# GpSimd forms the attention's reciprocal roots by powers, the weighting uses 64-token stationary tiles, and the keys go ahead of the output

### What does this kernel compute?

```python
WS, OWS, PAD, HEADS, DH = 8, 12, 2, 6, 16
def _layernorm(x, axis=-1, eps=1e-5):
    m = jnp.mean(x, axis=axis, keepdims=True)
    v = jnp.var(x, axis=axis, keepdims=True)
    return (x - m) / jnp.sqrt(v + eps)
...
# windowed attention of layer 0
qkv = jnp.einsum('oc,bchw->bohw', qkv_w, x) + qkv_b[None, :, None, None]
qs, ks, vs = jnp.split(qkv, 3, axis=1)
ks = unfold_windows(ks, nh, nw)     # 12 x 12 keys for each window of 8 x 8
vs = unfold_windows(vs, nh, nw)
qs, ks, vs = map(split_heads, (qs, ks, vs))
qs = qs * SCALE
attn = jnp.einsum('bqd,bkd->bqk', qs, ks)
attn = attn + rel_pos_emb(qs, rel_height, rel_width)
attn = jax.nn.softmax(attn, axis=-1)
out = jnp.einsum('bqk,bkd->bqd', attn, vs)
...
out = jnp.einsum('oc,bchw->bohw', proj_w, out) + proj_b[None, :, None, None]
...
# feed-forward part, with values rounded to a 5-bit exponent and 2-bit mantissa ahead of each product
h = jax.nn.relu(_qlinear(x, W1, b1))
y = _qlinear(h, W2, b2)
```

### What does the change do?

- The chain of ten VectorE operations for the roots at tile 4 (all_roots) is gone. GpSimd forms the same roots, with one addition of the epsilon and one power (exponent -0.5) of 128 x 17 elements for the input norm and the stream norm (roots_of), and the same two with 128 x 8 elements for the norm ahead of the feed-forward part (root_of_z). The semaphore of the roots is split in two.
- On GpSimd the roots stand behind the gather and the halo copy of the strip and ahead of its two normalisations. At the end of the first pass two of VectorE's statistics functions move ahead of ffn_apply.
- In weigh the stationary tiles of the probabilities are 64 tokens wide instead of 32: for each tile of the strip 2 matmuls in place of 4 on the rest of the keys, and 12 in place of 24 on the first 128 keys. Operands and sums are the same.
- At tile 0 TensorE makes the keys of strip n+1 (parts 0 and 1) ahead of the feed-forward output of strip n-2 instead of behind it. ScalarE stores part 0 of the keys ahead of that output and part 1 behind it.

```diff
@@ -223,7 +223,7 @@
         bn6_z = sb("bn6_z", [128, TILES, 6])
         z8c = sb("z8c", [128, TILES, C], F8)
         z8ct = sb("z8ct", [C, 2, 512], F8)
-        power = sb("power", [128, TILES])
+        power = sb("power", [128, AT_F])
         h16c = sb("h16c", [128, 4, 512], F16)
         h8c = sb("h8c", [128, NK, 2, 512], F8)
         y16c = sb("y16c", [128, 2, 4, C], F16)
@@ -345,8 +345,8 @@
         proj_ready = signal("proj_ready", 2)
         res_loaded = semaphore("res_loaded")
         ln1_bn = signal("ln1_bn", 2)
-        newton = signal("newton", 8)
-        root = signal("root", 1)
+        root = signal("root", 2)
+        root_z = signal("root_z", 2)
         xn2_ready = signal("xn2_ready", 1)
         xn2_summed = signal("xn2_summed", 2)
         pool_ready = signal("pool_ready", 1)
@@ -779,18 +779,18 @@
                     pe.wait_ge(v_loaded[1], n * V_LOADS + V_LOADS)
                 pe.wait_ge(exp_ready.sem, exp_ready.at(n, 2 * p + 2))
                 at = (p % 4) * NH * VC
-                for part in range(4):
-                    tok_ = slice(32 * part, 32 * part + 32)
+                for half in range(2):
+                    tok_ = slice(64 * half, 64 * half + 64)
                     mm(pv[tok_, at:at + NH * VC], probs[0:C, p % 2, NH, tok_],
-                       vrest[:, 2 * p + part // 2, :, :].rearrange("p i d -> p (i d)"),
-                       start=True, stop=False, skip_group_check=True, tile_position=(0, 32 * part))
+                       vrest[:, 2 * p + half, :, :].rearrange("p i d -> p (i d)"),
+                       start=True, stop=False, skip_group_check=True, tile_position=(0, 64 * half))
                 for i in range(NH):
-                    for part in range(4):
-                        tok_ = slice(32 * part, 32 * part + 32)
+                    for half in range(2):
+                        tok_ = slice(64 * half, 64 * half + 64)
                         last = mm(pv[tok_, at + i * VC:at + (i + 1) * VC],
-                                  probs[:, p % 2, i, tok_], vmain[:, 2 * p + part // 2, i, :],
+                                  probs[:, p % 2, i, tok_], vmain[:, 2 * p + half, i, :],
                                   start=False, stop=True, skip_group_check=True,
-                                  tile_position=(0, 32 * part))
+                                  tile_position=(0, 64 * half))
                 last.then_inc(pv_ready.sem, 1)
 
             def flip_heads(n, b, again=True):
@@ -850,13 +850,13 @@
                             weigh(n - 1, TILES - 1)
 
                     if p == 0:
+                        if ahead:
+                            make_keys(n + 1, 0)
+                            make_keys(n + 1, 1)
                         if b2:
                             pe.wait_ge(exp_ready.sem, exp_ready.at(n, 2))
                             output(n - 2, 0)
                             output(n - 2, 1)
-                        if ahead:
-                            make_keys(n + 1, 0)
-                            make_keys(n + 1, 1)
                     if p == 1:
                         if ahead:
                             make_keys(n + 1, 2)
@@ -1273,11 +1273,12 @@
                         store_x(n + 2, 1)
                     exponents(n, p, on)
                     if p == 0:
+                        if ahead:
+                            store_keys(n + 1, 0)
                         if b2:
                             output(n - 2, 0)
                             output(n - 2, 1)
                         if ahead:
-                            store_keys(n + 1, 0)
                             store_keys(n + 1, 1)
                     if p == 1:
                         if ahead:
@@ -1625,27 +1626,6 @@
                 dve.sem_inc(gate, 1)
                 for r in range(2):
                     gather_rows(V, xt, xr, xn, r).then_inc(xt_first, 1)
-
-            def all_roots(step, first, count, f=None, x=None, m=None):
-
-                if f is not None:
-                    dve.wait_ge(ffn_bn.sem, ffn_bn.at(f, 4))
-                    dve.sem_inc(gate, 1)
-                if x is not None:
-                    dve.wait_ge(x_bn.sem, x_bn.at(x, 2))
-                    dve.sem_inc(gate, 1)
-                if m is not None:
-                    dve.wait_ge(ln1_bn.sem, ln1_bn.at(m, 2))
-                    dve.sem_inc(gate, 1)
-                    dve.wait_ge(xn2_ready.sem, xn2_ready.at(m, 0))
-                    dve.sem_inc(gate, 1)
-                last = V.tensor_scalar(rs_v[:, AT_X:AT_F], mv_xs[:, :, 1], 1e-6, None, ALU.add)
-                if first + count > AT_F:
-                    last = V.tensor_scalar(rs_v[:, AT_F:AT_Z], mv_fz[:, 0:TILES, 1], 1e-5, None, ALU.add)
-                last.then_inc(newton.sem, 1)
-                dve.wait_ge(newton.sem, newton.at(step, 1))
-                rsqrt(roots, step, 128, count, newton, 1,
-                      [(0, count, rs_y[:, first:first + count], root)], first)
 
             def normalise(n, b, slot=None, summed=None):
 
@@ -1705,15 +1685,12 @@
                     if p == 3 and b1:
                         residual(n - 1, 1, 1 - par)
                         ffn_stats(n - 1, 1, 1 - par)
-                    if p == 4:
-                        all_roots(n, 0, AT_Z, f=n - 1 if b1 else None,
-                                  x=n + 2 if on.x2 else None, m=n - 2 if b2 else None)
-                        if b1:
-                            ffn_apply(n - 1, 0, 1 - par, n)
+                    if p == 4 and b1:
+                        ffn_apply(n - 1, 0, 1 - par)
                     if p == 5:
                         normalise(n, 0)
                         if b1:
-                            ffn_apply(n - 1, 1, 1 - par, n)
+                            ffn_apply(n - 1, 1, 1 - par)
                     if p in (6, 7) and b1:
                         hidden(n - 1, 2 * p - 12)
                         hidden(n - 1, 2 * p - 11)
@@ -1729,18 +1706,15 @@
                 output(N - 2, 0)
                 residual(N - 1, 1, 1)
                 ffn_stats(N - 1, 1, 1)
-                all_roots(N, 0, AT_Z, f=N - 1)
-                ffn_apply(N - 1, 0, 1, N)
-                ffn_apply(N - 1, 1, 1, N)
                 next_stats(N - 2)
                 stream_stats(N - 2)
-                all_roots(N + 1, 0, AT_F, m=N - 2)
+                ffn_apply(N - 1, 0, 1)
+                ffn_apply(N - 1, 1, 1)
                 for i in range(2 * NK):
                     hidden(N - 1, i)
                 output(N - 1, 1)
                 next_stats(N - 1)
                 stream_stats(N - 1)
-                all_roots(N + 2, 0, AT_F, m=N - 1)
                 normalise_last()
                 dve.wait_ge(pool_ready.sem, pool_ready.at(N - 1, 1))
                 V.tensor_copy(pool_parts[:, STRIPS - 2:STRIPS, :], pv[0:PROW, SUMS:SUMS + 4].rearrange(
@@ -1758,10 +1732,10 @@
                     last = V.bn_aggr(mv_fz[:, t, :], bn6[:, t, :])
                 last.then_inc(ffn_bn.sem, 1)
 
-            def ffn_apply(n, u, par, step):
+            def ffn_apply(n, u, par):
 
                 if u == 0:
-                    dve.wait_ge(root.sem, root.at(step, 1))
+                    dve.wait_ge(root_z.sem, root_z.at(n, 2))
                     dve.wait_ge(zt_flip.sem, zt_flip.at(n, 0))
                     dve.sem_inc(gate, 1)
                 for t in range(4 * u, 4 * u + 4):
@@ -1813,7 +1787,7 @@
             def normalise_last():
 
                 n = N - 1
-                dve.wait_ge(root.sem, root.at(n + 3, 1))
+                dve.wait_ge(root.sem, root.at(n + 2, 2))
                 dve.sem_inc(gate, 1)
                 dve.wait_ge(pool_ready.sem, pool_ready.at(n, 0))
                 dve.sem_inc(gate, 1)
@@ -2079,9 +2053,33 @@
                 P.memset(power[:, :], -0.5)
                 pool.wait_ge(setup_dve, 1)
 
+            def roots_of(step, x=None, m=None):
+
+                if x is not None:
+                    pool.wait_ge(x_bn.sem, x_bn.at(x, 2))
+                    pool.sem_inc(gate, 1)
+                if m is not None:
+                    pool.wait_ge(ln1_bn.sem, ln1_bn.at(m, 2))
+                    pool.sem_inc(gate, 1)
+                P.tensor_scalar(rs_v[:, AT_X:AT_F], mv_xs[:, :, 1], 1e-6, 1.0, ALU.add, ALU.mult
+                                ).then_inc(root.sem, 1)
+                pool.wait_ge(root.sem, root.at(step, 1))
+                P.tensor_tensor(rs_y[:, AT_X:AT_F], rs_v[:, AT_X:AT_F], power[:, :], ALU.pow
+                                ).then_inc(root.sem, 1)
+
+            def root_of_z(f):
+
+                pool.wait_ge(ffn_bn.sem, ffn_bn.at(f, 4))
+                pool.sem_inc(gate, 1)
+                P.tensor_scalar(rs_v[:, AT_F:AT_Z], mv_fz[:, 0:TILES, 1], 1e-5, 1.0, ALU.add, ALU.mult
+                                ).then_inc(root_z.sem, 1)
+                pool.wait_ge(root_z.sem, root_z.at(f, 1))
```

(20 more changed lines are left out.)

### What did one profiled run look like?

One profiled execution on the slowest core, in us unless ns is written; L12 is line 12 of the kernel. 1 busy time (PEld: TensorE's weight loads), 2 busy tenths in 40 slices (PEclk: granted clock), 3 DMA queues, 4 the chain that ended last, 5 costly groups with the idle time before them and its releaser, 6 DMA issues.

```text
span 1051.5 us, 49027 instructions; the slowest of 8 cores (1023.4 to 1051.5 us)
## 1 busy us (share of the span) xinstructions
PE 868.0 (83%) x20469; PEld 680.3 (65%) x20469; DVE 760.3 (72%) x2548; ACT 556.7 (53%) x1119; POOL 390.3 (37%) x626
## 2 busy tenths in 40 slices
PE   4798988989879998889889998898886895667664
PEld 3476767777767777777677776777775884334333
DVE  5544768677776867768786786876777596899993
ACT  2333453646546463645646455463553572578776
POOL 1212233442525254242634425352022000377776
PEclk9779999999998999999999999999996996778765
DMA  8534424345252535344243352423208020022211
GB/s 226 97 64 65 83 55 82 64 91 106 52 110 50 99 67 91 89 69 111 50 111 77 78 115 46 103 48 94 69 29 272 31 92 2 1 90 92 83 69 61
DMA packets 113572, 86.33 MB, mean 82 GB/s; under 512 B 88754, under 2 KB 98802, under 8 KB 113130
## 3 DMA queue, kind: packets, MB, share of 16 engines
q1 hardware_dynamic: 113354, 83.20, 35.5%
HBM read 46.77 MB, written 26.43 MB: 70 GB/s over the span
## 4 chain that ended last, share of the span: by engine, by line
PE 60%; DVE 18%; issue 11%; ACT 5%; SPq 3%; DMA 2%; POOL 1%; ACTq 0%; DVEq 0%; POOLq 0%
PE scores_x L745 9%; PE flipped L764 8%; PE bank L724 7%; PE pv L790 4%; PE pv L784 3%; PE misc L817 3%; PE bank L693 3%; SPq L440 3%; PE bank L702 3%; PE bank L727 3%; DVE z8c L1939 2%; PE flipped L943 2%; DVE z L1939 2%; PE bank L682 2%; PE flipped L954 2%
## 5 line engine op out<-in xcount | busy, mean ns | idle before, releaser
L1679 DVE TENSOR_REDUCE maxes<-scores_x 128x6 f32<-128x864 f32 x128 | 133.5, 1043 | 63.9 <-PE scores_x L745 63.7
L2087 POOL TENSOR_SCALAR x_new<-x_new,mv_xs,rs_y 120x96 f32<-120x96 f32 x126 | 86.2, 699 | 249.2 <-DVE rs_y L1537 249.2
L745 PE MATMUL scores_x<-keys,queries 64*64 64x144 f32 x3072 | 131.6, 298 | 23.5 <-DVE shifted L1687 11.6
L1261 ACT ACTIVATE probs<-flipped 128x512 f32<-128x512 f32 x128 | 76.7, 600 | 110.6 <-PE flipped L767 109.7
L724 PE MATMUL bank<-xt,wq 97*32 97x64 f32 x3072 | 120.5, 230 | 17.4 <-issue 10.5
L764 PE MATMUL flipped<-ident,shifted 128*128 128x128 f32 x768 | 130.1, 288 | 1.5 <-issue 1.4
L727 PE MATMUL bank<-xr,wq 97*32 97x64 f32 x3072 | 121.6, 230 | 11.6 <-issue 11.3
L745 PEld LDWEIGHTS scores_x<-keys,queries 64*64 64x64 f32 x3072 | 94.8, 136 | 49.1 <-issue 43.3
L1258 ACT ACTIVATE probs<-flipped 128x384 f32<-128x384 f32 x128 | 62.4, 488 | 114.6 <-PE flipped L764 109.0
L724 PEld LDWEIGHTS bank<-xt,wq 97*32 97x32 f32 x3072 | 99.6, 116 | 34.8 <-issue 33.7
L1687 DVE TENSOR_TENSOR shifted<-scores_x,maxes 128x768 f32<-128x768 f32 x128 | 121.3, 948 | 0.0
(11 more groups left out here) (241 smaller groups left out, 1895.6 us busy)
## 6 DMA issues: line engine op xcount, KB each, us to landing
vmain<-v_kept SPq DMA_DIRECT2D x96, 102.0 KB, 2.4
v_kept<-v_new SPq DMA_DIRECT2D x17, 430.3 KB
x_new<-x_dram SPq DMA_DIRECT2D x16, 409.2 KB, 4.0
xn_kept<-xn SPq DMA_DIRECT2D x16, 388.0 KB, 3.5
x_tok<-tok_dram SPq DMA_DIRECT2D x16, 384.0 KB, 3.7
x_kept<-x SPq DMA_DIRECT2D x16, 384.0 KB
keys<-kst SPq DMA_DIRECT2D x96, 53.2 KB
queries<-xn_kept SPq DMA_DIRECT2D x13, 388.0 KB, 4.9
```

What stands on the lines that cost most here:

```text
L745: last = mm(score[e][64 * j:64 * j + 64, g * NKEY:(g + 1) * NKEY], queries[64 * e:64 * e + 64, par, g, w, :], keys[64 * e:64 * e + 64, g, ...
L1261: run(probs[:, p % 2, NG:NH + 1, :].rearrange("p i n -> p (i n)"), flipped[:, 1, :], ACT.Exp).then_inc(exp_ready.sem, 1)
L1679: V.tensor_reduce(maxes[:, p % 2, :, :], sc, AX.X, ALU.max).then_inc(max_ready.sem, 1)
L2087: last = P.tensor_scalar(x_new[:, t, 0:C], x_new[:, t, 0:C], mv_xs[0:XP, t, 0:1], rs_y[0:XP, AT_X + t:AT_X + t + 1], ALU.subtract, ALU.mult)
```

### What were the times without the change?

| what | value |
| --- | --- |
| time, median of 3 | 1049.15 us (1047.81 to 1058.58) |
| the profiled execution's own time | 1053.84 us |
| its span, on the slowest core (the cores lie at 1023.4 to 1051.5) | 1051.5 us |
| busy over the span: TensorE, its weight loads, VectorE, ScalarE, GpSimd | 83%, 65%, 72%, 53%, 37% |
| stretch of 450 to 500 us: TensorE, VectorE, ScalarE, GpSimd busy | 44.61, 38.01, 25.93, 18.78 us |
| the same stretch, granted TensorE clock | 1.00 |
| ScalarE's evacuation L1332 on the chain of waits, in one strip and in the next | at 432.65 us and at 477.47 us |
| the roots on VectorE on the chain of waits, L1642 to the last L1537 | from 453.81 us to 455.86 us |
| VectorE on the chain of waits at tiles 3 to 5 of a strip | from 449.94 us to 459.34 us |
| share of the chain of waits: TensorE, VectorE, issue, ScalarE, GpSimd | 60%, 18%, 11%, 5%, 1% |

### What did the forecast say?

The prediction took the strips as the bound, 44.8 us each with about 4.8 us of TensorE idle; its terms summed to 2.8 us per strip, 39 us over 14 strips, less about 2 us and a little, giving 1016 us, range 990 to 1042.

### Faster or slower?

Faster: a run takes 4.1% less time than it did.

| | before | after |
| --- | --- | --- |
| median of the runs on one chip | 1051.78 us | 1008.58 us (1002.54 to 1016.72) |
| ratio | | 0.9588, 95% interval 0.9492 to 0.9684 |
| span of the profiled core | 1051.5 us | 1010.2 us |

The change makes the kernel faster by 4.1%, 43 us. The forecast was 1016 us, with a range of 990 to 1042 us.

The account below looks back on a forecast made before the run.

Parts of the forecast that it names:

- largest term: Weighting, each tile: 28 matmuls instead of 56 save an estimated 0.15 us of 0.80 us, 1.2 us per strip of eight tiles.
- the term for the roots: VectorE's chain at tile 4: moving it to GpSimd removes 2.05 us of VectorE's stream, taken as 0.7 us per strip.
- that for the keys: Tile 0: key products put ahead of the output fill TensorE's 0.90 us wait for ScalarE's exponents, 0.9 us per strip.
- strongest rival: Weighting and roots: each weighting grows 0.2 us, VectorE waits for GpSimd, other gains shrink to 10 us; 1065 us; slower 0.06.
- GpSimd's long power: Roots on GpSimd: 206 ns per column gives about 3.5 us for 17 columns, for which GpSimd has room.
- At the end of the pass it stands bare: End of the pass: GpSimd's long power is not hidden and gives back about 2 us.

### Why was the prediction right in its time and wrong about the weighting?

The kernel was forecast at 1016 us (990 to 1042) and took 1008.58 us, a ratio of 0.9588 to the kernel before. The range holds the time, but that the sum came so near is in part luck. Its largest term, 1.2 us per strip for the weighting, had the wrong sign for the weighting itself and left out the stalls, by which the wide tiles gain most; the term for the roots was about half of what it measured; and that for the keys is not shown in the time.

**The main cause is that TensorE seldom runs out of instructions now.** TensorE's instructions arrive in blocks of 256, one DMA packet each. At the border between two blocks TensorE can stall, that is, pause for over 250 ns. In the kernel before, at stalled borders, the packet started 1.56 us behind the border before, took 1.11 us, and was in use 1.43 us after it had landed, 4.14 us in the whole (medians). 46 of 148 blocks of a core lasted less than 3.5 us, 72% of these ended in a stall, and a core stalled for 43.9 us in the first pass (60 to 770 us). The wide weighting tiles halve the instructions of the weighting, and the stalls are 8.2 us. With only the narrow tiles put back into the changed kernel, the stalls were 58.3 us and the ratio was 0.9968 (0.9920 to 1.0015) instead of 0.9588: of a gain of 4.1%, 3.8 points hang on the tiles. Of the Trainium skill, the page "Runtime: NRT & Kernel Launch", section "Instruction fetch mechanics", says that instructions are refilled in 16 KiB blocks of 256 instructions, and the trace agrees, with 164 packets of 16.4 KB for 42,169 recorded instructions. The same section holds the cost of a crossing to be mostly hidden. By that rule the tiles would have gained nothing at the borders; the measurement decides, at 43.9 us of stalls on a core.

**The weighting.** The prediction gave it 0.80 us per tile, let it shorten by 0.15 us, and said that 0.4 us would go if the number of instructions bounded it. That step failed. Within a weighting the wide tiles are slower: from 0.73 us (0.31 us on the rest of the keys and 0.42 us on the first 128) to 0.99 us (0.33 and 0.66). Over all cores, with each interval from one matmul to the next counted up to 250 ns, TensorE spent 6.49 us per strip on weighting with narrow tiles and 8.02 us with wide ones, the rest of the program being the same. That is 24 us more over 16 strips. The number of instructions did cost time, though not where the weighting stands: the more of them, the sooner a block of 256 is used up, and the stall falls wherever the border lies, among queries and scores as well. The waits of TensorE called issue, 21 us in the 300 us from 300 to 600 us, were in the trace and were left out of the sum. The prediction's strongest rival had the size of this right, 0.2 us more per weighting, but no gain from the stalls to set against it.

The balance of the wide tiles, from the changed kernel and from the same kernel with the narrow tiles put back: stalls fall by 50 us in the first pass, the weighting grows by 24 us, and TensorE's other groups get shorter by 1.2 us per strip, 19 us over 16 (scores 7.56 to 7.28 us, queries 6.94 to 6.43, the rest by 0.4). That makes 45 us, and the ratios are apart by 3.8%, 40 us. The balance is rough: the first 250 ns of each stall stand both in the stalls and in the time of the groups, some 13 us, and the two traces are from chips on which the kernel before differs by 0.9%.

**A part of those 19 us goes with the clock.** The granted clock fell now and then to 0.5, that is from 2.4 to 1.2 GHz. Between 190 and 640 us the eight cores show 22 such falls with the narrow tiles put back, each of them shortly behind a stall of 1.2 to 5.0 us at a border; in the kernel before this holds for 17 of 19 falls, and in the changed kernel there are 4 falls in all, 3 of them behind such a stall. The clock of that stretch was 0.987 with the narrow tiles and 1.000 with the wide ones. But a stall at a border is not the only pause that a fall follows. With the wide tiles alone there were 24 falls and with the roots left on VectorE 23, at clocks of 0.991 and 0.988, and in the 5 us ahead of 23 and of 17 of them there was no such stall but a pause of 1.1 to 1.4 us, all but one of them ahead of the scores, where TensorE waits for VectorE. So the clock of 1.000 in the changed kernel took the roots as well as the tiles.

**The roots.** The prediction took 0.7 us per strip of the 2.05 us that VectorE's chain lasted. With the roots left on VectorE and the rest of the change made, the kernel took 1016.47 us, ratio 0.9773, 1.9 points or 19 us above the changed kernel, and the strip was longer by 1.3 us: the term was about half of what it measured. It was sized by TensorE's wait for the shifted scores, 4.2 us from 300 to 600 us. With the wide tiles alone, and the stalls down to 1.6 us, the same wait was 9.9 us, so the stalls had stood in front of a part of it. The term also had nothing for the clock, at most 8.5 us of the 19 by an estimate from its 0.988 against 1.000 over 710 us. VectorE hardly waits for GpSimd's power, as forecast; the kernel after shows, from 300 to 600 us:

```profile
DVE z L1742 <- POOL rs_y L2077: 1.4, 7, 0.2
```

GpSimd's long power was put at 3.5 us by columns from the 8-column one, and takes 3.08 us. At the end of the pass it stands bare, as forecast: VectorE's last normalisation waits 4.0 us for it, where VectorE's own last chain of the pass took 1.9 us in the kernel before.

**The keys.** The prediction took 0.9 us per strip for filling the 0.90 us gap ahead of the output. With the keys put back behind the output, that wait was there again (5.5 us from 300 to 600 us, 0.8 us per strip), but the time, 1003.56 us with a ratio of 0.9636 (0.9557 to 0.9715), can't be told from the changed kernel's 0.9588 (0.9492 to 0.9684). The mechanism is shown in the trace, its worth in time is not.

**Why the parts don't add up.** Roots and keys together, without the wide tiles, gave 0.3% (ratio 0.9968, interval 0.9920 to 1.0015, so nothing that is clear of noise), and the wide tiles alone 1.2% (0.9881), but all three 4.1%. With roots and keys moved and the narrow tiles kept, TensorE went on sooner, 51 blocks of a core lasted under 3.5 us instead of 46, and the stalls were 58.3 us instead of 43.9; with the wide tiles alone the stalls were 1.6 us and the wait for VectorE 9.9 us instead of 4.2. So each part uncovers what the other takes away, and only together is neither in the way.

**Number or narrowness.** The wide tiles halve the number of instructions and also change the tiles' width. To part the two, either 14 short matmuls or one long one of like array time were added to each wide weighting: 1072.74 us against 1051.41 us, with stalls of 12.0 us against 0.5 us. This shows that many short matmuls bring stalls back at the borders and cost time, but the short ones were 32 columns wide as well, and the stalls that came back were fewer than the 30 us expected of them. That the width itself has no part in the stalls is thus not shown by that run. What speaks for the supply is in the kernel before: TensorE went on 1.30 to 1.57 us after a packet had landed in eight of ten stalls, whatever came next, and 100 of 410 stalled borders stood ahead of a tile of 64 columns or more. What decides whether a short block stalls stays open: of blocks under 3.5 us 72% did in the kernel before, 87% with the narrow tiles put back, and 35% with the short matmuls added.

### What carries over to other kernels?

When TensorE shows waits for issue at no particular line, number its records and look whether the pauses repeat every 256; if they do, fewer and larger instructions can help even where each of them is slower for its work, here 0.99 us against 0.73 us per weighting. A wait that looks small beside a busy engine, as the 4.2 us for VectorE here, is no bound on what that engine's work costs, as another wait may stand in front of it. Judge parts of a change by taking each away from the whole as well as by adding it alone: here the same two parts were worth 0.3% without the third and, together with it, some 2.9 points.

### What did the runs show of the hardware that was not expected?

- TensorE can run out of instructions. At stalled borders in the kernel before it was 1.56 us from a border to the start of the next packet, 1.11 us for the packet, and 1.43 us until the records went on, 4.14 us for 256 instructions (medians). The packets took 0.9 to 1.7 us from 455 to 500 us.
- By the rows of the chain of waits, four 32-column stationary tiles side by side did the 24 matmuls of a weighting on the first 128 keys in 0.42 us, 17.5 ns each. Two 64-column tiles did 12 of them in 0.66 us, 55 ns each, so halving the count tripled the time of one.
- A single short pause of TensorE can go ahead of a fall of the clock: with the narrow tiles put back, all 22 falls of the granted clock to 0.5 between 190 and 640 us on the eight cores came behind a stall of 1.2 to 5.0 us at a border, and with the wide tiles alone 23 of 24 came behind a wait for VectorE of 1.1 to 1.4 us. Not every such pause is followed by a fall: in that stretch the eight cores show 65 pauses of 1.1 to 1.4 us away from the borders with the wide tiles alone.
- GpSimd's power took 1.64 us for 8 columns and 3.08 us for 17: by these two points some 160 ns for a column and 0.35 us beside them, an estimate.
